# One part store and three buffers in a transformer's front, and ScalarE norms and earlier weight sums in its second keys stage

**Profile.** How to read it: one execution, slowest core, us unless ns; L and a number is a source line. 1 busy time by engine, 2 the same in 40 slices (tenths; PEclk the granted TensorE clock), 3 DMA queues, 4 the chain that set the end, 5 groups by cost and what they waited for, 6 DMA issues and landing times. The chain is left out here.

```text
span 1784.8 us, 30931 instructions
## 1 busy us (share of the span) xinstructions
PE 1609.3 (90%) x10249; PEld 1108.2 (62%) x10250; DVE 957.9 (54%) x1855; ACT 940.9 (53%) x1509; POOL 441.0 (25%) x491
## 2 busy tenths in 40 slices
PE   6859999999999958999799999999579986997998
PEld 5733333333333317788678888888468976896887
DVE  6634555655644536777623333333376554755884
ACT  5549999999999943433322222222133434343432
POOL 0001212212111112555512222222333013001665
PEclk9969999999999978999999999999889987998999
DMA  8985458657615029222541111111402020000001
GB/s 268 260 286 131 122 157 197 139 166 172 136 39 84 19 57 372 92 75 104 178 166 51 49 53 50 50 47 53 139 24 72 1 71 1 1 1 4 25 32 39
DMA packets 92114, 177.77 MB, mean 100 GB/s; under 512 B 13504, under 2 KB 47808, under 8 KB 88864
## 3 DMA queue, kind: packets, MB, share of 16 engines
q1 hardware_dynamic: 85016, 155.42, 31.0%
q0 software_dynamic: 6992, 20.95, 3.7%
HBM read 96.67 MB, written 79.65 MB: 99 GB/s over the span
## 5 line engine op out<-in xcount | busy, mean ns | idle before, releaser
L772 ACT ACTIVATE probs<-ps_s 128x1024 f32<-128x1024 f32 (+3 forms) x640 | 511.8, 937 | 11.3 <-PE ps_s L835 7.9
L852 PE MATMUL ps_o<-probs,V 128*17 128x512 f32 (+3 forms) x2560 | 292.9, 536 | 0.7 <-POOL probs L760 0.7
L760 POOL TENSOR_SCALAR_AFFINE_SELECT probs<-probs 128x512 f32<-128x512 f32 x128 | 92.0, 724 | 432.4 <-ACT probs L772 431.1
L1565 DVE COPY slot_hT<-ps_hT 128x512 f32<-128x512 f32 x71 | 49.1, 692 | 195.1 <-PE ps_hT L1607 195.1
L835 PEld LDWEIGHTS ps_s<-Q_even,K_even 50*128 50x128 f32 x640 | 55.7, 186 | 136.9 <-ACT probs L772 119.9
L1615 PE MATMUL ps_slot_y<-we_out,slot_hT 128*128 x568 | 135.2, 381 | 2.0 <-issue 0.9
L835 PE MATMUL ps_s<-Q_even,K_even 50*128 50x512 f32 (+3 forms) x640 | 124.6, 445 | 11.7 <-DMA Q_even<-shift_parts 11.0
L2088 POOL TENSOR_TENSOR h_lo<-h,h_hi 128x512 fp32r<-128x512 f32 x64 | 89.5, 1417 | 181.9 <-DVE h L2134 181.9
L835 PEld LDWEIGHTS ps_s<-Q_odd,K_odd 50*128 50x128 f32 x640 | 54.9, 183 | 123.4 <-ACT probs L772 116.3
L835 PE MATMUL ps_s<-Q_odd,K_odd 50*128 50x512 f32 (+3 forms) x640 | 122.5, 439 | 0.5
L1974 ACT ACTIVATE probs<-ps_s,neg_row_max 128x512 f32<-128x512 f32 (+2 forms) x80 | 49.4, 624 | 119.8 <-DVE neg_row_max L1936 119.8
(11 more groups left out here) (263 smaller groups left out, 3912.2 us busy)
## 6 DMA issues: line engine op xcount, KB each, us to landing
qk_stacks<-qk_hi SPq DMA_DIRECT2D x64, 256.0 KB, 3.8
weight_parts<-weight_hi SPq DMA_DIRECT2D x20, 512.0 KB, 4.4
weight_parts<-weight_lo SPq DMA_DIRECT2D x20, 512.0 KB, 5.1
we_hi<-weight_parts SPq DMA_DIRECT2D x20, 512.0 KB, 7.0
we_lo<-weight_parts SPq DMA_DIRECT2D x18, 512.0 KB, 12.2
slot_rows<-slots_in SPq DMA_DIRECT2D x71, 128.5 KB, 2.0
qk_stacks<-qk_lo SPq DMA_DIRECT2D x32, 256.0 KB, 3.9
we_hi<-attended_parts SPq DMA_DIRECT2D x16, 512.0 KB, 5.7
```

The source lines that it names most:

```text
L760: pool.affine_select(out=block_of, in_=block_of, compare_op=ALU.is_ge, fill=0.0, base=0, pattern=[[0, HG], [1, P]], channel_multiplier=-1) ...
L772: act.activation(probs[:, at % PROB_BUFS, 2 * p:2 * p + 2, off:BT], ps_s[:, s % SCORE_BUFS, :, off:BT], ACT.Exp).then_inc(exp_ok, 1)
L852: last = pe.matmul(ps_o[32 * h:32 * h + DH + 1, s % 2, off:BT], k["V"][:, group, SEQ_TILES * b + t, h, :], probs[:, at % PROB_BUFS, h, off ...
L1565: dve.tensor_copy(hT[:, :, :], ps_h[:, :, :]).then_inc(hT_ok, 1)
```

**Old kernel.**

| | before |
|---|---|
| median of 3 runs | 1791.71 us (1790.19 to 1802.17) |
| profiled execution, its time and span | 1786.55 us, 1784.8 us |
| busy share of PE, DVE, ACT, POOL | 90%, 54%, 53%, 25% |
| 20 to 100 us: PE, DVE, ACT busy | 65.45, 49.17, 43.94 us |
| 20 to 100 us: PEclk, DMA share, GB/s | 0.91, 0.99, 298 |
| 200 to 260 us (attention): PE, ACT busy | 59.93, 59.26 us |
| stores of high parts, of low parts | 64 and 32, of 256 KB; 3.8 and 3.9 us from issue to landing |

**Computes.**

```python
x = x + _L0_attn_ref(_layernorm(x), wq, wk, wv, wo)      # 16 heads, causal
x = x + _L0_ffn_ref(_layernorm(x), router, ...)          # 8 experts, top 2
x = x + _L1_attn_ref(_layernorm(x), W)
x = x + _L1_ffn_ref(_layernorm(x), W1, b1, W2, b2)

def _layernorm(x, eps=1e-05):
    m = jnp.mean(x, axis=-1, keepdims=True)
    v = jnp.var(x, axis=-1, keepdims=True)
    return (x - m) / jnp.sqrt(v + eps)

def _L1_attn_ref(x, W):
    kv = x @ W.T
    K, V = (kv[..., :d], kv[..., d:])
    scores = jnp.einsum('bqd,bkd->bqk', x, K) + mask
    return x + jnp.einsum('bqk,bkd->bqd', jax.nn.softmax(scores, axis=-1), V)

def _quantize(W):
    gamma = jnp.mean(jnp.abs(W))
    return jnp.clip(jnp.round(W / (gamma + EPS)), -1.0, 1.0)
```

**Patch.** In the front each part is stored once (two slots a head and side, high and low), with three buffers in place of two, and the block loops are written out; a stack load reads a pair of slots and the high part once more, so each unit has eight stack loads for four. The wait for the last stores moves from the end of the front to the next stages, behind the first loads of shifts. In phase_keys ScalarE applies the norms of blocks 1 to 3 of the first batch, and takes the sums of absolute weights after blocks 1 and 2 of the second batch. Semaphores of the stages ahead of the last are cleared at the start of the last stage.

```diff
 Q_SLOTS, K_SLOTS = (0, 0, 1), (0, 1, 0)
-STACK_LOADS = 4
+STACK_LOADS = 8
+PART_BUFS, PART_STORES = 3, 4 * DC
...
+def wait_parts(eng, k, blocks):
+    for j in range(PART_BUFS):
+        eng.wait_ge(k["parts_out"][j], 16 * PART_STORES * len(range(j, blocks, PART_BUFS)))
+def norm_shift(dve, w, b, j):
+    dve.wait_ge(w["std_ok"], b + 1)
+    dve.reciprocal(w["rstd"][:, j], w["std"][:, j]).then_inc(w["rstd_ok"], 1)
+    dve.wait_ge(w["rstd_ok"], b + 1)
+    dve.scalar_tensor_tensor(out=w["shift"][:, j], in0=w["moments"][:, j, :, 0], scalar=-1.0, in1=w["rstd"][:, j],
+                             op0=ALU.mult, op1=ALU.mult).then_inc(w["shift_ok"], 1)
+def norm_apply_act(act, w, b, j, out, first, shifts):
+    act.wait_ge(w["shift_ok"], shifts)
+    for t in range(TB):
+        last = act.activation(out(t), w["X"][:, bass.ds(first + TB * b + t, 1), :], ACT.Identity,
+                              scale=w["rstd"][:, j, t:t + 1], bias=w["shift"][:, j, t:t + 1])
+    last.then_inc(w["xn_ok"], 1)
 def phase_qkv(k):
...
-        STORES = DC * (len(Q_SLOTS) + len(K_SLOTS))
+        qk_hi = sb("qk_hi", [P, PART_BUFS, 4, BT], F32R)
+        qk_lo = sb("qk_lo", [P, PART_BUFS, 4, BT], F32R)
         w_raw = sb("w_raw", [P, 3, DC, D], F32)
...
         xnT_lo = sb("xn1T_lo", [P, 2, DC, BT], F32R)
-        qk_hi = sb("qk_hi", [P, 2, 4, BT], F32R)
-        qk_lo = sb("qk_lo", [P, 2, 4, BT], F32R)
         square = sb("square", [P, 2, 4, BT], BF16)
...
         x_in = sems(k, "x_in", "even odd")
-        parts_out = sems(k, "parts_out", "even odd")
+        parts_out = k["parts_out"]
         t_ok, t_hi_ok, t_lo_ok = sems(k, "qkv", "t_ok t_hi_ok t_lo_ok")
...
                 for b in range(BLOCKS):
-                    j = b % 2
+                    j = b % PART_BUFS
                     t0 = b * BT % SEQ
-                    for m, slots in enumerate((Q_SLOTS, K_SLOTS)):
+                    for m in range(2):
                         to = io["qk"][m, b * BT // SEQ].rearrange("(c g) p s r t -> c r (g p s) t", c=DC)
-                        for wanted, part, done in ((0, qk_hi, hi_ok), (1, qk_lo, lo_ok)):
+                        for n, (part, done) in enumerate(((qk_hi, hi_ok), (qk_lo, lo_ok))):
                             for c in range(DC):
                                 sp.wait_ge(done, 4 * b + DC * m + c + 1)
-                                for row, slot in enumerate(slots):
-                                    if slot == wanted:
-                                        sp.dma_start(to[c, DH * row:DH * row + DH, :, t0:t0 + BT],
-                                                     part[:, j, DC * m + c].bitcast(F32)).then_inc(parts_out[j], 16)
-                for j in range(2):
-                    sp.wait_ge(parts_out[j], 16 * STORES * (BLOCKS // 2))
+                                sp.dma_start(to[c, DH * n:DH * n + DH, :, t0:t0 + BT],
+                                             part[:, j, DC * m + c].bitcast(F32)).then_inc(parts_out[j], 16)
                 sp.wait_ge(ones_out, 16)
...
                 pool.memset(ones[:, :], 1.0).then_inc(ones_ok, 1)
-                for parity in range(2):
-                    pool.wait_ge(parts_out[parity], 16 * STORES * (SEQ // BT // 2))
+                wait_parts(pool, k, SEQ // BT)
                 load_stacks(pool, io, 0, 0, k["first_stacks"][0], k["first_stacks"][1], k["first_in"])
...
                 def body(i, j, n):
-                    wait_past(act, parts_out[j], 16 * STORES * n)
+                    at = i % PART_BUFS
+                    wait_past(act, parts_out[at], 16 * PART_STORES * (i // PART_BUFS))
                     wait_past(act, n_ok, i - 1 if not isinstance(i, int) or i else 0)
...
                         scale = DH ** -0.5 if c < DC else 1.0
-                        act.activation(qk_hi[:, j, c], ps_qk[:, c], ACT.Copy, scale=scale)
+                        act.activation(qk_hi[:, at, c], ps_qk[:, c], ACT.Copy, scale=scale)
                         act.activation(square[:, j, c], ps_qk[:, c], ACT.Square, scale=scale).then_inc(hi_ok, 1)
...
                     act.activation(by_head(w_hi, n), raw_by_head(n), ACT.Copy).then_inc(w_hi_ok, 1)
-                over_blocks(act, BLOCKS, body)
+                for i in range(BLOCKS):
+                    body(i, i % 2, i // 2)
...
                     dve.wait_ge(hi_ok, 4 * i + c + 1)
+                    at = i % PART_BUFS
                     if c < DC:
-                        op = dve.scalar_tensor_tensor(out=qk_lo[:, j, c], in0=ps_qk[:, c], scalar=DH ** -0.5,
-                                                      in1=qk_hi[:, j, c].bitcast(F32), op0=ALU.mult, op1=ALU.subtract)
+                        op = dve.scalar_tensor_tensor(out=qk_lo[:, at, c], in0=ps_qk[:, c], scalar=DH ** -0.5,
+                                                      in1=qk_hi[:, at, c].bitcast(F32), op0=ALU.mult, op1=ALU.subtract)
                     else:
-                        op = dve.tensor_tensor(qk_lo[:, j, c], ps_qk[:, c], qk_hi[:, j, c].bitcast(F32), ALU.subtract)
+                        op = dve.tensor_tensor(qk_lo[:, at, c], ps_qk[:, c], qk_hi[:, at, c].bitcast(F32), ALU.subtract)
                     op.then_inc(lo_ok, 1)
...
-    for m, stack in enumerate((Q, K)):
+    for m, (stack, slots) in enumerate(((Q, Q_SLOTS), (K, K_SLOTS))):
+        pair = DH * slots.index(1) - DH
+        alone = (pair + 2 * DH) % STACK_ROWS
         for side in range(2):
...
             at = HALF * side
-            eng.dma_start(stack[at:at + STACK_ROWS].bitcast(F32), src).then_inc(sem, 16)
+            eng.dma_start(stack[at + pair:at + pair + 2 * DH].bitcast(F32), src).then_inc(sem, 16)
+            eng.dma_start(stack[at + alone:at + alone + DH].bitcast(F32), src[0:DH]).then_inc(sem, 16)
...
                 with where_unsafe(sp):
+                    wait_parts(sp, k, BLOCKS)
                     load_stacks(sp, io, 0, 0, Q, K, loaded)
...
                 with where_unsafe(pool):
+                    wait_parts(pool, k, BLOCKS)
                     pool.memset(mask[:, :], 0.0).then_inc(mask_ok, 1)
...
         Q, K = ((k["first_stacks"][n], sb(name, [P, 2, SEQ], F32R)) for n, name in enumerate(("Q_odd", "K_odd")))
+        part_hi, part_lo = sb("weight_hi", [P, 2, CHUNK], F32R), sb("weight_lo", [P, 2, CHUNK], F32R)
         probs = sb("probs", [P, PROB_BUFS, HG, BT], F32)
...
         pick = sb("denominator_pick", [P, HG, 32], F32R)
-        part_hi, part_lo = sb("weight_hi", [P, 2, CHUNK], F32R), sb("weight_lo", [P, 2, CHUNK], F32R)
         ps_s = mem.enter_context(nc.psum_tensor("ps_s", [P, SCORE_BUFS, 2, BT], F32))
...
                 load_shifts(sp, 0, 0)
+                wait_parts(sp, k, BLOCKS)
                 load_ones(sp, io, K[1], ones_in)
...
             sum_ok = sem(k, "sum_ok")
+            norm["shift"], norm["shift_ok"] = sb("ln3_shift", [P, 2, TB], F32), sem(k, "ln3_shift_ok")
         T0 = b * SEQ_TILES
...
-                norm_root(act, norm, 0, 0)
+                def root(i):
+                    norm_root(act, norm, i, i % 2)
+                    if i and not b:
+                        norm_apply_act(act, norm, i, i % 2, lambda t: xn[:, i, t:t + 1, :], T0, i)
+                def size_of(m):
+                    act.wait_ge(mlp_in, 32)
+                    if m:
+                        act.wait_ge(size_ok, m)
+                    act.activation(absolute[:, :], k["mlp_raw"][m].rearrange("p c n -> p (c n)"), ACT.Abs,
+                                   accum_out=size[:, m:m + 1]).then_inc(size_ok, 1)
+                root(0)
                 q_high(0)
-                norm_root(act, norm, 1, 1)
+                root(1)
                 for i in range(SEQ_BLOCKS):
...
                     if not b and i + 2 < SEQ_BLOCKS:
-                        norm_root(act, norm, i + 2, i % 2)
+                        root(i + 2)
                     for g in range(2):
...
                     if b and i + 2 < SEQ_BLOCKS:
-                        norm_root(act, norm, i + 2, i % 2)
-                if b:
-                    act.wait_ge(mlp_in, 32)
-                    for m in range(2):
-                        if m:
-                            act.wait_ge(size_ok, m)
-                        act.activation(absolute[:, :], k["mlp_raw"][m].rearrange("p c n -> p (c n)"), ACT.Abs,
-                                       accum_out=size[:, m:m + 1]).then_inc(size_ok, 1)
+                        root(i + 2)
+                    if b and i in (1, 2):
+                        size_of(i - 1)
...
                     norm_measure(dve, norm, i, j, T0)
-                    norm_apply(dve, norm, i, j, lambda t: xn[:, i, t:t + 1, :], T0)
+                    if i and not b:
+                        norm_shift(dve, norm, i, j)
+                    else:
+                        norm_apply(dve, norm, i, j, lambda t: xn[:, i, t:t + 1, :], T0)
...
             def _(pool):
+                clear(pool, k["stale"])
```

(13 more changed lines are left out.)

**Predicted.** One store wait was taken to set the front's end, the blocks otherwise running at TensorE's pace. Gains of 15 + 3.8 + 5.5 + 3 + 1 = 28.3 us, all on the path, gave 1763.5 us, range 1753 to 1776.

**Outcome.** Run time went down by 1.7%.

| | before | after |
|---|---|---|
| median of 4 runs each | 1795.27 us (1790.19 to 1802.17) | 1765.18 us (1764.10 to 1769.22) |
| profiled execution, its time and span | 1786.55, 1784.8 us | 1765.90, 1764.0 us |
| first scores of attention start | 125.53 us | 104.56 us |

The ratio is 0.9829, with a 95% interval of 0.9801 to 0.9857: of 1795.27 us, 30.1 us are saved (interval 25.7 to 35.7). The kernel became faster, by 1.7%. Eight later runs of the kernel before have a median of 1791.6 us; against all twelve (median 1791.8 us) the saving is 26.6 us.

What follows compares the result with a forecast made beforehand.

Steps and rivals of the forecast that it cites:

- The stall's size: Front: of ScalarE's single 16.5 us wait for a store, 15 us were taken as gained.
- The stall's reason: Front: block 0's stores come free late because transfers are busy; with three buffers the first reuse is block 3's, a block later.
- The stores left fit easily: Front: with 32 of 96 stores of 256 KB (8.4 MB) gone, the remaining stores fit easily into the blocks.
- The later wait for the last stores: Front's end: moving the wait behind the next stage's first loads frees about the store's landing, 3.8 us.
- The first batch's norms on ScalarE: First batch's keys: VectorE's norms took 7.73 us beside GpSimd's adds; ScalarE needs 1.5 plus about half: 5.5 us gained.
- The sums for the gammas: Second batch's keys: TensorE stood 5.19 us before the gammas' sum; GpSimd's last remainder keeps part, so 3 us gained.
- The clearing at the end: Very end of the kernel: fewer semaphores cleared there, about 1 us gained, a guess.
- The rival: Attention: eight stack loads instead of four hold up each of eight units by 4.5 us, together 36 us, giving 1799 us.

**Why the prediction was right, and where a step was off.**

The main cause of the outcome is the front, where a stall of 16.5 us is gone: the first attention scores start at 104.56 us in place of 125.53, 21.0 us sooner. With the front's part of the change alone the kernel took 1774.16 us against 1791.91, a ratio of 0.9904 (0.9878 to 0.9930), with its first scores at 104.46 us. The total of 1763.5 us was forecast; 1765.18 was measured. That it came so near is in part luck: the front gained 2.2 us more than forecast and the first batch's norms 3.4 us less, and stages that nobody edited spread by 10 us over eight profiles.

- **The stall's size (15 us forecast).** It was right in size: the front's arithmetic ends 18.2 us sooner. Of that 16.5 us are the stall. Most of the other 1.7 us lies behind it: from block 6's start to the end the kernel before took 21.3 us and the changed one 19.7. The granted clock there was 0.50 from 90 to 100 us and 0.84 from 100 to 110 us, after TensorE had stood still, against 1.00 up to 90 us in the changed kernel; that this is the reason is argued, not shown.
- **The stall's reason.** This step failed. I put the stall at the first reuse of a buffer, with block 0's stores coming free late. It stood at block 6, for block 4's stores, from about 78 to 94 us. The first unit's stack loads, which GpSimd issues at 64.84 us, cut the transfers from 335 to 193 GB/s. With those loads moved behind all stores, and nothing else changed in the kernel before, ScalarE never waited for a store and the front's arithmetic ended near 96.7 us in place of 115.5. From 68 to 84 us the DMA engines took 324 packets of the loads, of 7.2 KB on the mean, and 337 of the stores, of 1.8 KB: the loads got 73.7% of the engines' time, the stores 24.9%. The Trainium skill, in "DMA: Bandwidth & Descriptors", section "Queues, rings and completion order", says that each DMA engine takes packets from its queue rows in turn; the trace agrees, with 324 packets beside 337.
- **"The stores left fit easily".** Only with the third buffer. With the stores cut but two buffers, 11.9 us of the stall came back and the first scores started at 116.67 us. With three buffers but each part stored as often as before, 6.5 us came back and the stores went on to the end of the stage: 120.29 us. So either one, with the later wait, gains 8.9 or 5.2 us, and both together 21.0; neither can be named as the one cause.
- **The later wait for the last stores (3.8 us forecast).** With the wait put back at the front's end the first scores started 4.6 us later. Between the kernels before and after the gap from VectorE's end to the first scores shrank by 2.7 us.
- **The first batch's norms on ScalarE (5.5 us forecast).** Mis-sized. The stage lasted 52.98 us before and 50.90 after, 2.1 us less. Block 1 did gain 5.4 us against the stage's start, since ScalarE took 2.08 us where VectorE had taken 7.73. But block 2's shift, 128x4 elements, took 2.13 us beside GpSimd's addition in place of 0.16, ScalarE's norms took 2.07 us and not 1.5, and TensorE stood 3.05 us for them. The forecast took its price from block 1 alone, the slow one: for blocks 2 and 3 VectorE had needed only 1.39 and 1.38 us, less than ScalarE needs. With the additions moved behind the norms the shift took 0.16 us and TensorE's wait fell to 1.09 us. The Trainium skill, in "SBUF — State Buffer", section "Who interferes with whom", says that a VectorE instruction with two inputs from SBUF contends with a GpSimd instruction that reads SBUF. The shift has two such inputs, and the trace agrees.
- **The sums for the gammas (3 us forecast).** About right. TensorE's idle time there was 5.19 us before the product and 0.79 us after it, and is 2.70 us after it now: 3.3 us less. The gaps were the same within 0.01 us in all three profiles with the old order of this stage, and within 0.01 us in all five with the new one. The stage took 51.42 us and now 48.11, but its length alone would not show it: the old order took 51.42 us at a mean granted clock of 0.79 and, with only the front's part of the change, 48.65 us at 0.86.
- **The clearing at the end (1 us, a guess).** Mis-sized: from the start of VectorE's last addition to the end it took 7.76 us and now 5.50, so 2.3 us. With the front's part of the change alone, and the clearing where it was, it took 7.7 us.
- **The rival (doubled stack loads slow every unit, 1799 us).** Refuted: from the first scores to the next stage attention took 536.7 us before and 537.4 after, 0.7 us for all eight units. The 4.5 us that the rival took per unit were not a wait for stack loads: TensorE's first scores waited for the load of the shifts.

The terms measured are 21.0 for the front, 2.1, 3.3 and 2.3: 28.7 us, within the interval of 25.7 to 35.7 of the timed 30.1, and 2.1 above the 26.6 by all twelve runs of the kernel before. The two profiles differ by only 20.8 us; 6.6 us of what is missing lie in the tokens' and experts' stages, which nobody edited: 611.1 us in the one and 617.7 in the other, where eight profiles of that code spread from 611.1 to 621.4 us.

**What to carry to other kernels.**

A single long wait for a store does not say which buffer's reuse it was, or why the store was late: place it in time, and look for other transfers that began shortly before. A third buffer and fewer bytes can each be too little and do together what neither does alone; where the old bytes stay, the buffer moved most of the wait to the end of the stage. When work leaves an engine because a neighbour slows it there, check that what stays behind does not meet the same neighbour.

**What the runs showed of the hardware.**

Loads can be far dearer than their bytes: 3.1 MB of stack loads, into 48 partitions at a time, held all 16 DMA engines at a share of 1.01 and moved 143 GB/s with nothing beside them, where SyncE's stores moved 331 to 335 GB/s. That GpSimd issued them is not the reason. The kernel before has SyncE issue the same loads for the third unit, and the DMA view from 213 to 229 us, where almost nothing else moves, shows the same rate:

```profile
DMA packets 344, 2.43 MB, mean 152 GB/s; under 512 B 48, under 2 KB 48, under 8 KB 48
q1 hardware_dynamic: 343, 2.42, 101.2%
```

What in these loads makes them slow, the 48 partitions, the layout or the direction, was not tried.

A VectorE instruction of 128x4 elements took 0.16 us alone and 2.13 us when it started 0.26 us into a GpSimd addition of 128x1024, so its size says little of what it costs on the path.
